# Three rescheduled pieces of a fused RWKV-style layer, and a token-major last normalisation

**Trace summary.** How to read it: one execution, slowest core, us unless ns; L and a number is a source line. 1 busy time by engine, 2 the same in 40 slices (tenths; PEclk the granted TensorE clock), 3 DMA queues, 4 the chain that set the end, 5 groups by cost and what they waited for, 6 DMA issues and landing times.

```text
span 1025.5 us, 18683 instructions; the slowest of 8 cores (1014.8 to 1025.5 us)
## 1 busy us (share of the span) xinstructions
PE 944.9 (92%) x6326; PEld 630.0 (61%) x6326; DVE 566.0 (55%) x805; ACT 361.4 (35%) x661; POOL 228.0 (22%) x310
## 2 busy tenths in 40 slices
PE   1798899999999999989999799999999999999991
PEld 1465566666666666646666466666666666566660
DVE  4998941111213414438798766133565447588787
ACT  3867411344421120113425564311111114476440
POOL 2632420000000002000135634201020112333320
PEclk9898999999999999999999899999999999999995
DMA  8980146999966999964896027999999962654763
GB/s 202 221 197 2 21 65 119 224 243 238 244 124 120 172 227 184 196 194 183 155 196 117 2 77 174 207 227 213 217 224 233 190 132 35 186 82 70 186 152 131
DMA packets 49916, 163.64 MB, mean 160 GB/s; under 512 B 5536, under 2 KB 17056, under 8 KB 49056
## 3 DMA queue, kind: packets, MB, share of 16 engines
q0 software_dynamic: 27216, 81.34, 46.8%
q1 hardware_dynamic: 17424, 55.75, 18.4%
q10 hardware_dynamic: 5184, 25.36, 7.3%
HBM read 190.09 MB, written 21.10 MB: 206 GB/s over the span
## 4 chain that ended last, share of the span: by engine, by line
PE 71%; DVE 12%; issue 6%; DMA 6%; ACT 2%; DVEq 1%; POOL 0%; SPq 0%; ACTq 0%; POOLq 0%
PE ps L618 69%; DVE M L1011 5%; DMA wsl<-wt_o 4%; DVE X L962 1%; DMA rows<-xr 1%; DMA x4b<-tmp 1%; DVE S L1053 1%; DVE S L1050 1%; DVE x4b L962 1%; PE ps L565 1%; DVE X L1070 1%; PE ps L568 1%; PE ps L554 0%; DVE mb L1106 0%; DVE x4a L962 0%
## 5 line engine op out<-in xcount | busy, mean ns | idle before, releaser
L618 PE MATMUL ps<-M,wsl 128*128 128x342 bf16 (+1 forms) x2304 | 350.0, 312 | 4.1 <-DVE mb L1023 3.7
L618 PEld LDWEIGHTS ps<-M,wsl 128*128 128x128 bf16 x2304 | 228.0, 99 | 114.5 <-issue 6.0
L618 PE MATMUL ps<-mb,wsl 128*128 128x342 bf16 (+2 forms) x1536 | 229.3, 312 | 10.2 <-DVE mb L1106 5.1
L618 PE MATMUL ps<-Xh,wsl 128*128 128x342 bf16 (+1 forms) x1536 | 222.9, 308 | 0.0
L618 PEld LDWEIGHTS ps<-mb,wsl 128*128 128x128 bf16 x1536 | 150.4, 98 | 89.4 <-issue 13.2
L618 PEld LDWEIGHTS ps<-Xh,wsl 128*128 128x128 bf16 x1536 | 149.4, 97 | 73.4 <-issue 0.2
L618 PE MATMUL ps<-Xh,w 128*128 128x342 bf16 (+1 forms) x768 | 114.5, 310 | 1.6 <-ACT Xh L821 1.4
L1021 DVE TENSOR_TENSOR tmp<-ps,s_t 128x342 f32<-128x342 f32 (+1 forms) x41 | 21.0, 512 | 162.9 <-PE ps L618 127.4
L618 PEld LDWEIGHTS ps<-Xh,w 128*128 128x128 fp8e4 x768 | 75.5, 98 | 40.7 <-issue 4.4
L1011 DVE SCALAR_TENSOR_TENSOR M<-dif,vec,aT 128x342 bf16<-128x342 f32 (+1 forms) x144 | 89.9, 695 | 8.3 <-POOL dif L462 8.2
L762 ACT ACTIVATE r_t<-ps 128x342 f32<-128x342 f32 (+1 forms) x48 | 21.8, 454 | 135.9 <-PE ps L618 122.6
(11 more groups left out here) (115 smaller groups left out, 798.4 us busy)
## 6 DMA issues: line engine op xcount, KB each, us to landing
ffst<-wt_ffn SPq DMA_DIRECT2D x64, 512.0 KB, 12.0
X<-xB ACTq DMA_DIRECT2D x12, 688.0 KB, 16.1
x1s<-X ACTq DMA_DIRECT2D x12, 688.0 KB, 10.5
wsl<-wt_r POOLq DMA_DIRECT2D x16, 512.0 KB, 9.7
wsl<-wt_k POOLq DMA_DIRECT2D x16, 512.0 KB, 10.9
wsl<-wt_v POOLq DMA_DIRECT2D x16, 512.0 KB, 10.6
wsl<-wt_o POOLq DMA_DIRECT2D x16, 512.0 KB, 26.1
wsl<-wt_ck POOLq DMA_DIRECT2D x16, 512.0 KB, 16.6
```

Of the source, the lines that this page charges most:

```text
L618: mm = e.matmul(bank(key)[:, lo:W], lhs[:, k, :], rhs, start=(k == 0), stop=(k == CH - 1))
```

**Old kernel.**

| what | value |
| --- | --- |
| time, three runs | 1032.5 us median (1030.03 to 1153.48) |
| the profiled execution | 1027.05 us |
| its span, slowest core (the others from 1014.8) | 1025.5 us |
| TensorE busy with matmuls | 944.9 us (92%) |
| VectorE, ScalarE, GpSimd busy | 566.0, 361.4, 228.0 us |
| granted TensorE clock, 340 to 405 us | 1.00 |
| granted TensorE clock, 405 to 460 us | 0.97 |
| granted TensorE clock, 540 to 580 us | 0.93 |
| granted TensorE clock, 1002 to 1008 us | 0.50 |
| VectorE busy in 500 to 540 us (o, block 2) | 34.55 of 40 us |
| DMA share in 340 to 405 us and 405 to 460 us | 0.98 and 0.86 |

**Computes.**

```python
# x: (4, 2048, 2048); every W is 2048 x 2048; layernorm over the last axis, eps 1e-5
def attn(x):
    h = layernorm(x) * g1 + b1
    hp = shift(h)                                   # one token later
    xr, xk, xv = (mu * h + (1 - mu) * hp for mu in (mu_r, mu_k, mu_v))
    r = sigmoid(xr @ Wr.T); k = xk @ Wk.T; v = xv @ Wv.T
    ek = exp(u + k)
    x = x + (r * (ek * v / (ek + 1e-8))) @ Wout.T
    h2 = layernorm(x) * g2 + b2
    xr2, xk2 = (mu * h2 + (1 - mu) * shift(h2) for mu in (cmu_r, cmu_k))
    return x + sigmoid(xr2 @ Cr.T) * (square(relu(xk2 @ Ck.T)) @ Cv.T)
x = layernorm(x + attn(x))
scale = mean(abs(Wf)); ternary = clip(round(Wf / (scale + 1e-10)), -1, 1)
x = layernorm(x + x @ (ternary * scale).T + bias)
```

**Modification.**

- Stage o and ck: block 1's fourth normalisation pass and all of block 2's move to later steps of ck; the matmuls of statistics 4 and 5 stand two and three units later in TensorE's program, each `math` step likewise; statistics 4 get a third pair of sum tiles.
- Ternary halves: the four that VectorE worked off in a row after step 12 of v are gone from there. Loads from half 6 on wait for (ck, 8, 0); halves 6 and 7 are made in ck's block 1, halves 8 to 15 in its block 2 and 16 to 31 in cr/cv (before: 10 to 17 in ck and 18 to 31 in cr/cv).
- Normalisation 11 (the last stage's third block): its sums are formed per token with the data as the matmuls' stationary operand and one column of 1/2048 moving (24 small matmuls), the block is transposed to tokens on partitions by 48 transposes in 12 groups of four, and ScalarE and VectorE each take 6 of the groups out of PSUM with the factor and shift applied as per-partition numbers. The result goes out as rows, `outR`, in six stores.

```diff
-S_SET = {3: 0, 4: 0, 5: 0, 6: 0, 7: 1, 8: 2, 9: 0, 10: 0, 11: 0}
-S_PREV = {4: 3, 5: 4, 6: 5, 9: 6, 10: 9, 11: 10}
+S_SET = {3: 0, 4: 3, 5: 0, 6: 0, 7: 1, 8: 2, 9: 0, 10: 0, 11: 0}
+S_PREV = {5: 3, 6: 5, 9: 6, 10: 9, 11: 10}
...
-    outB = nc.dram_tensor("outB", [3, 128, CH, XP], F32, kind="ExternalOutput").ap()
+    outB = nc.dram_tensor("outB", [2, 128, CH, XP], F32, kind="ExternalOutput").ap()
+    outR = nc.dram_tensor("outR", [W, D], F32, kind="ExternalOutput").ap()
...
+    yr = [at(f"yr{t}", [128, D], F32, 33024 + 8192 * t) for t in range(3)]
...
-             (7, 2): (10, 0), (9, 2): (10, 1), (11, 2): (10, 2), (13, 2): (10, 3)}
+             (6, 2): (10, 0), (8, 2): (10, 1), (10, 2): (10, 2), (12, 2): (10, 3)}
...
+    Z2_AT = [(15, 0), (1, 1), (4, 1), (8, 1)]
+    LASTU = U[("f8", SL - 1, 2)]
+    Y_BANK = [P_SQ] + [(LASTU + 1 + i) % 6 for i in range(6)]
...
+            if t == 6:
+                e.wait_ge(s_mm, U[("ck", 8, 0)] + 1)
...
-        for b in range(3):
+        for b in range(2):
             for g in range(4):
                 e.wait_ge(s_z, z_count(8 + b) + g + 1)
                 e.dma_start(out=outB[b, :, 4 * g:4 * g + 4, :], in_=x4(b, 4 * g, 4)).then_inc(s_out[g], 16)
+        for t in range(3):
+            skip = 256 - TOK[2] if t == 2 else 0
+            for h in range(2):
+                e.wait_ge(s_za, 5 + 2 * t + h)
+                e.wait_ge(s_zd, 6 + 2 * t + h)
+                e.dma_start(out=outR[TOK[t] + skip:TOK[t] + 128, 1024 * h:1024 * h + 1024],
+                            in_=yr[t][skip:128, 1024 * h:1024 * h + 1024]).then_inc(s_out[t], 16)
         for g in range(4):
-            e.wait_ge(s_out[g], 48)
+            e.wait_ge(s_out[g], 64 if g < 3 else 32)
...
+        def last_stats():
+            one = ones[:, 0:1]
+            e.wait_ge(s_ab, 8)
+            e.wait_ge(s_fS, FOLD[(11, 6)] + 1)
+            for t in range(3):
+                for h in range(2):
+                    e.matmul(fin_col(0, t, h), S[S_SET[11]][:, h, 1 + TOK[t]:129 + TOK[t]], one,
+                             start=True, stop=True)
+            wait_f8(e, SL - 2, 2)
+            for t in range(3):
+                e.matmul(fin_col(0, t, 2), x4c(2, SL - 2)[:, 1 + TOK[t]:129 + TOK[t]], one,
+                         start=True, stop=True)
+            e.wait_ge(s_fQ, FOLD[(11, 6)] + 1)
+            for t in range(3):
+                for h in range(2):
+                    e.matmul(fin_col(1, t, h), S2[S_SET[11]][:, h, 1 + TOK[t]:129 + TOK[t]], one,
+                             start=True, stop=True)
+            f = FOLD[(11, 7)]
+            for i in range(2):
+                if i:
+                    wait_f8(e, SL - 1, 2)
+                    for t in range(3):
+                        e.matmul(fin_col(0, t, 3), x4c(2, SL - 1)[:, 1 + TOK[t]:129 + TOK[t]], one,
+                                 start=True, stop=True)
+                e.wait_ge(s_sq, SQI[(11, 7)] + 1 + i)
+                for t in range(3):
+                    mm = e.matmul(fin_col(1, t, 2 + i), sqt[:, f % 2, i, 1 + TOK[t]:129 + TOK[t]], one,
+                                  start=True, stop=True)
+            mm.then_inc(s_st, 1)
+
+        def last_rows():
+            for i in range(12):
+                t, j = i // 4, i % 4
+                if 0 < i < 7:
+                    e.wait_ge(s_ea, EV[ORDER[LASTU - 6 + i]])
+                elif i >= 7:
+                    if (i - 7) % 2:
+                        e.wait_ge(s_zd, 6 + (i - 7) // 2)
+                    else:
+                        e.wait_ge(s_za, 5 + (i - 7) // 2)
+                for c in range(4):
+                    tr = e.transpose(y_bank(i)[:, 128 * c:128 * c + 128],
+                                     x4c(2, 4 * j + c)[:, 1 + TOK[t]:129 + TOK[t]], ident[:, :])
+                tr.then_inc(s_lift, 1)
...
-            if key == ("o", 3, 2):
+            if key == ("o", 5, 2):
                 ln_stats(4)
-            if key == ("ck", 3, 0):
+            if key == ("ck", 6, 0):
                 ln_stats(5)
...
-        ln_stats(11)
+        last_stats()
+        last_rows()
...
-                if b and s == 4:
+                if b and s == 2 + 2 * b:
                     math(2 + b)
...
-                if b == 0 and s == 3:
+                if b == 0 and s == 7:
                     math(5)
...
+                if (s, b) == (SL - 2, 2):
+                    square5(b, s - 1)
+                elif s % 2 and s + b > 1 and (s, b) != (SL - 1, 2):
                     square5(*((b, s - 2) if s > 1 else (b - 1, SL - 1)))
-                if (s, b) == (SL - 1, 2):
-                    square5(b, s)
...
-        math(11)
+        f = FOLD[(11, 7)]
+        e.wait_ge(s_fQ, f - 1)
+        for i in range(2):
+            wait_f8(e, SL - 2 + i, 2)
+            e.activation(sqt[:, f % 2, i, 1:343], x4c(2, SL - 2 + i)[:, 1:343], AF.Square).then_inc(s_sq, 1)
+        e.wait_ge(s_var1, 3)
+        e.activation(rstd[:, 0, :], var[:, 0, :], AF.Ln, bias=_f32(EPS_LN)).then_inc(s_ln1, 1)
+        e.wait_ge(s_ln1, 6)
+        e.activation(rstd[:, 0, :], rstd[:, 0, :], AF.Exp, bias=_f32(0.0), scale=_f32(-0.5)).then_inc(s_rs1, 1)
+        e.wait_ge(s_nmr, 6)
+        for i in range(0, 12, 2):
+            t, j = i // 4, i % 4
+            e.wait_ge(s_lift, 49 + i)
+            e.activation(yr[t][:, 512 * j:512 * j + 512], y_bank(i)[:, 0:512], AF.Identity,
+                         bias=nmr[:, 0, t:t + 1], scale=rstd[:, 0, t:t + 1]).then_inc(s_za, 1)
...
-                if (s, b) == (LAST - 1, 2):
-                    for _ in range(4):
-                        tern(t)
-                        t += 1
...
-                if b and s == 4:
+                if b and s == 2 + 2 * b:
                     math(2 + b)
                 if b == 1 and s in (5, 7, 9, 11):
                     z2(0, s // 2 - 2)
-                if b == 2 and s in (5, 8, 11, 14):
-                    z2(1, s // 3 - 1)
+                if b == 2 and s in (7, 10, 13):
+                    z2(1, s // 3 - 2)
                 if b == 1 and s >= 9:
                     lerp2(0, 0, s - 9)
                 if b == 2 and s < 9:
             for s in range(SL):
                 for key in mix_step(b, s):
                     lerp2(*key)
-                if b == 0 and s == 3:
+                if b == 0 and s == 1:
+                    z2(1, 3)
+                if b == 0 and s == 7:
                     math(5)
-                if b == 0 and s in (5, 8, 11, 14):
-                    z2(2, s // 3 - 1)
-                if b and s % 4 == 2:
-                    tern(10 + 4 * (b - 1) + s // 4)
+                if (s, b) in Z2_AT:
+                    z2(2, Z2_AT.index((s, b)))
+                if b == 1 and s in (11, 14):
+                    tern(6 + (s - 11) // 3)
+                if b == 2 and s % 2 == 0:
+                    tern(8 + s // 2)
         for s in range(SL - TAIL):
             for b in range(3):
                 evict_cv(s, b)
                 if s % 2 == 0 and s >= 2:
                     fold4(6, "cv", b, s // 2 - 1)
                 if b == 1:
-                    tern(18 + s + s // 6)
-                if (s, b) in ((5, 2), (11, 2)):
-                    tern(18 + s + s // 6 + 1)
+                    tern(16 + s + s // 3)
+                if b == 2 and s % 3 == 2:
+                    tern(17 + s + s // 3)
...
-                if s % 2 and s >= 3:
+                if (s, b) == (SL - 2, 2):
+                    fold4(9, "f8", b, 6)
+                elif s % 2 and s >= 3 and (s, b) != (SL - 1, 2):
                     fold4(9, "f8", b, s // 2 - 1)
                 if b and s == 1:
                     fold4(9, "f8", b - 1, 7)
                     fold_end(8 + b)
-        fold4(9, "f8", 2, 7)
-        fold_end(11)
-        math(11)
-        e.wait_ge(s_sq, SQI[(11, 7)] + 1)
-        lo = lo_of("f8", 2)
-        for g in range(5):
-            if g < 4:
-                scale_rows(11, x4(2, 4 * g, 4)[:, :, 1 + lo:343], 4)
-            if g > 0:
-                shift_rows(11, z_count(10) + g - 1, x4(2, 4 * g - 4, 4)[:, :, 1 + lo:343], 4)
+        e.wait_ge(s_st, 17)
+        e.reduce_sum(fin[:, :, :], ps[P_SUM][:, 0:24].rearrange("p (a t i) -> p a t i", a=2, t=3), AX.X,
+                     apply_absolute_value=False).then_inc(s_sf, 1)
+        e.wait_ge(s_sf, 17)
+        e.scalar_tensor_tensor(nmr[:, 0, :], fin[:, 0, :], -1.0, fin[:, 0, :],
+                               ALU.mult, ALU.mult).then_inc(s_nm2, 1)
+        e.wait_ge(s_nm2, 3)
+        e.tensor_add(var[:, 0, :], fin[:, 1, :], nmr[:, 0, :]).then_inc(s_var1, 1)
+        e.wait_ge(s_rs1, 6)
+        e.wait_ge(s_var1, 3)
+        e.scalar_tensor_tensor(nmr[:, 0, :], fin[:, 0, :], -1.0, rstd[:, 0, :],
+                               ALU.mult, ALU.mult).then_inc(s_nmr, 1)
+        e.wait_ge(s_nmr, 6)
+        for i in range(1, 12, 2):
+            t, j = i // 4, i % 4
+            e.wait_ge(s_lift, 49 + i)
```

(23 more changed lines are left out.)

**Outcome.** Slower: a run takes 1.1% more time than it did.

The changed kernel takes 1042.33 us (median; 1039.41 to 1048.08) against 1032.62 us: ratio 1.0106, 95% interval 1.009 to 1.0123. So it is 1.1% slower, clear of the noise but inside the band of 2% that counts as no change. Medians are over all executions; ratios and intervals leave out those in which the cores of one die ran longer at a lower granted clock. The profiled execution has a span of 1039.1 us on its slowest core, 1025.5 us before.

A forecast was written before the change was run, and what follows sets the result against it. The prediction took TensorE, 92% busy, to bound the kernel. A gain of about 13 us in the middle plus 4 us in the tail made 17 us, from 1032.5 to about 1016 us, range 1003 to 1029 us.

The forecast's parts named there:

- the last store: At the kernel's end, behind the transposes: the last store adds some 3.5 us to the tail.
- the ternary halves' new places: Eight halves between block 2's mixes in ck, each waiting for a load, and later weights in cr/cv: 4 us lost.
- the last normalisation's sums: In the tail, after f8's last matmul: the sums take some 5 us.
- the gain of the tail: From TensorE's last f8 matmul to the end: 22 to 25 us instead of 27.3 us, a gain of 4 us.
- its strongest way to the other side: VectorE stalls at halves in ck's block 2, transposes at half clock: ck loses about 15 us, tail 3 us; about 1035 us.
- waits and clock: In o and ck: up to 15.5 us of TensorE's waits removed, and another 2 us from the granted clock.
- taking six loads out of o: Six ternary loads leave the stretch with DMA engines 0.98 and 0.86 busy; o's weights, waited for 5.1 us, land then.
- the transposes at full clock: In the tail, after the sums: 48 transposes at 0.2 us each take 9.6 us.
- the transposes at half clock: In the tail: the 48 transposes take twice 9.6 us at a granted clock of 0.50.

The follow-up runs named there:

- the kernel with both edits: The changed kernel with whole stores of 128 rows and the ternary halves made where the kernel before made them: 1026.83 us, ratio 0.995 to the kernel before.

**Why the prediction was wrong.**

It forecast 1016 us, 1.6% faster, and the kernel came out 1.1% slower, at 1042.3 us. Two terms of its sum turned the gain into a loss: the last store, taken at 3.5 us, and the ternary halves' new places, taken at 4 us. A third, the last normalisation's sums, taken at 5 us, took away the gain of the tail.

**The main cause is two stores of 86 rows at the very end.** The prediction took 3.5 us for the last store; in the kernel before the last ones, of 688 KB, landed in a median of 3.1 us. The last token tile holds 86 new tokens, and its two stores of 344 KB each ran at a DMA share of 0.13, two of the sixteen engines (0.125), while all of the kernel's computing was over. From the last matmul of f8, the ternary matrix, to the end it took 39.1 us instead of 27.3 us, and 17.2 us of them lie behind the last transpose. With these stores widened to 128 rows, and nothing else changed, the kernel took 1030.75 us, ratio 1.0002 (0.9984 to 1.0021) to the kernel before: that is the whole slowdown. Storing rows 0 to 85 of the tile instead of 42 to 127 changed nothing (1041.04 us, share 0.13 again), so the number of rows is the cause, and not where they start. In the Trainium skill, "DMA: Bandwidth & Descriptors", section "Why a DMA increments its semaphore by 16 and not by 1", a transfer is given the largest number of engines up to 16 that divides the slowest dimension of both its sides. 86 is 2 x 43, so by that rule it is two engines, and the trace agrees: 0.13 is 2 of 16. Sizes other than 86 and 128 rows were not run.

**What the middle loses for the ternary halves was put at 4 us and was about 17 us on the slowest core.** A ternary half is half a slice of the last matrix that VectorE turns into fp8 once it is loaded; the change moved eight of them into ck's third block, where there had been four. The prediction named a stall there as its strongest way to the other side and gave it too little weight. Its gains were nearly right: it took 17.5 us for waits and clock, and TensorE was through o and ck in 232.95 us instead of 249.2 us, 16.2 us less on the slowest cores and 7.1 to 16.5 us core by core. The waits for sums and for o's weights were gone as forecast; that for ck's mixed operands fell only from 5.1 to 4.0 us. But VectorE mixes cr's operands between the eight halves, and stood 26.7 us at their loads between 600 and 660 us:

```profile
DVE ffsc L1117 <- DMA ffst<-wt_ffn: 26.7, 6, 10.3
```

That line is of VectorE's waits in the changed kernel (total us, times, longest us). The longest of them, and what VectorE did before TensorE could go on at 657.32 us (start us, us, engine, line, what [idle before <-releaser]):

```profile
642.99 1.25 DVE L1190 SCALAR_TENSOR_TENSOR Xh<-X,c2ng,sqt 128x342 bf16<-128x342 f32 x2
654.55 0.75 DVE L1117 TENSOR_SCALAR ffsc<-ffst,theta 128x1024 fp8e4<-128x1024 f32 x1 [10.30 <-DMA ffst<-wt_ffn]
655.41 1.28 DVE L1120 SCALAR_TENSOR_TENSOR w_t<-ffst,theta,ffsc 128x1024 fp8e4<-128x1024 f32 x1
656.61 0.57 DVE L1190 SCALAR_TENSOR_TENSOR Xh<-X,c2ng,sqt 128x342 bf16<-128x342 f32 x1
```

Nine such loads took a median of 13.0 us to land there, beside cr's and cv's weights; in the same stage before, five took 6.8 us. TensorE waited 13.4 us ahead of cr's third block (5.5 to 14.5 us over the cores), and 1.6 us more for sums. The rest of the 17.1 us that cr/cv took longer is mainly clock, which these stretches show (stretch and its us, busy us and instructions of PE, PEld, DVE, ACT and POOL, granted clock, DMA share, GB/s):

```profile
640.00:660.00 20.00, 6.60 (x38) 3.93 (x36) 5.62 (x7) 4.24 (x8) 2.32 (x3) 0.68 1.03 208
658.00:660.00 2.00, 2.00 (x9) 1.05 (x7) 0.00 (x0) 1.86 (x3) 0.00 (x0) 0.50 1.00 247
660.00:662.00 2.00, 2.00 (x13) 1.18 (x11) 0.00 (x0) 0.36 (x1) 0.00 (x0) 0.78 1.10 247
660.00:750.00 90.00, 90.00 (x620) 60.24 (x618) 40.73 (x62) 14.28 (x27) 12.83 (x19) 1.00 1.03 218
```

TensorE was busy for 6.6 of 20 us, and when it went on behind the wait the granted clock was 0.50, its lower level of 1.2 GHz, until about 661 us. The DMA share was 1.03 throughout. With the stores widened, the eight loads left out and VectorE's work on the halves kept, the wait vanished on all cores, and the kernel took 1022.12 us instead of the 1030.75 us with the stores widened alone. So VectorE waits for the loads and is not short of time itself. Whether they are late because the DMA engines are full or because two buffers let only two be under way was not taken apart.

**Moving the halves moves the wait.** The prediction treated taking six loads out of o as a gain, with the price elsewhere small. With the halves placed as in the kernel before and the rest changed, the 13.4 us were gone but o's weights were late again, and the kernel took 1038.45 us, not clear of the noise from 1042.33 us; with the stores widened too it took 1026.83 us, 5.4 us less than with the stores widened alone. With the stores widened, four halves in ck's third block and the rest in cr/cv, TensorE waited 7.8 us for cv's weights and 7.1 us for banks on the slowest core, and the kernel took 1035.39 us, more than without that move. Two stretches of the changed kernel show where DMA time is to be had, and where it is not:

```profile
455.00:545.00 90.00, 89.87 (x612) 59.70 (x611) 78.33 (x110) 32.42 (x56) 23.21 (x33) 1.00 0.84 175
545.00:600.00 55.00, 53.34 (x366) 35.11 (x363) 46.15 (x64) 36.52 (x79) 28.16 (x31) 1.00 0.24 53
```

Between 545 and 600 us, in which no load of weights for TensorE is issued, the share is 0.24, but VectorE is 84% busy there (46.15 of 55 us), and the change makes only two halves in it. Halves made there in number, with more than two buffers, were not tried.

**The tail's gain of 4 us was not there.** The prediction took 5 us for the sums, 9.6 us for the transposes at full clock and 3.5 us for the store, 18.1 us together, 27.7 us with the transposes at half clock, and chose 22 to 25 us between the two. The sums ended 14.0 us after f8's last matmul (999.96 to 1014.0 us): 3.7 us of wait for VectorE's folds, then 24 small matmuls in 10.4 us, 0.43 us each, at a granted clock of 0.50. The transposes took 8.1 us, less than forecast even though the clock was 0.50 for the first half of them. With the last normalisation as before, the rest changed, the kernel took 1030.93 us, and with the new one and its stores widened 1030.75 us: the same. In the latter the tail is 14.1 us to the end of the sums, 6.9 us for the transposes and 5.7 us behind them, 26.7 us; so what the forecast gained was lost in the sums. By the traces about 1 us is left (26.4 to 27.8 us over the cores against 27.7 to 28.0 us).

**What to carry to other kernels.**

Ask of every store at the end how many rows it has: here 128 rows instead of 86, more bytes over more DMA engines, made the kernel 10.7 us faster, and as nothing runs behind the last store the whole difference is in the time. When a step waits in order for a load, what it costs is set by how long the load takes in that place, with whatever else is under way; and where the DMA share is near 1 on both sides of a move, as it was here, moving loads can move the wait instead of removing it. So look for a stretch with a low DMA share first, and ask what the consumer has free there.

**What the runs showed of the hardware.**

- TensorE busy for 8.00 of 8.00 us with one-column f32 matmuls (1006 to 1014 us in the changed kernel) kept a granted clock of 0.50, which is 1.2 GHz; it rose only during the transposes behind them (0.50 from 1014 to 1018 us, 0.84 to 1022 us).
- With the same program on all eight cores, the waits for DMA differ widely between them: 5.5 to 14.5 us ahead of cr's third block in the changed kernel, and none to 8.1 us for o's weights in the kernel with both edits. The waits for VectorE's mixes in ck in the changed kernel were the same on all cores to 0.4 us.
